# Decoder layer on one core: the experts move into a pass and a stage of their own, and PSUM becomes one pool of seven banks

## The chip, the cores and the metric

One core of one Trainium2 chip. The metric is the device time of one execution in microseconds; lower is better. The time given is the median of several executions.

## What is computed

A pre-norm decoder layer on x and ctx of shape (32, 128, 256), 32 sequences of 128 tokens with 256 channels, in float32:

```
x = x + attn(LN(x))            # 16 heads; softmax over QK' of 128 x 128, and the row sum
                               # (einsum 'neab,neax->neax') weighs V: only the sum over b counts
x = x + cross(LN(x), ctx)      # 16 heads of 16, |i - j| <= 64 masked, softmax, PV, Wo
x = x + moe(LN(x))             # 8 experts 256 x 256, router softmax, top 2:
                               # sum over the two of (x We + p) * w
```

Each projection is done to nearly float32 accuracy: weights and activations are split in a high and a low fp32r part, and three products (high·high, high·low, low·high) are summed in PSUM.

## The kernel before, in words

**Tiling and stages.** The work is cut into 16 groups (NG) of two sequences (PAIR), and a group into four stages: PROJECT (LN 1, projections q1, k1, v1), SELF (self attention, out projection, residual, LN 2), CROSS (turned ctx and h2, k2, q2, v2, cross attention) and EXPERTS (out projection of the cross attention, residual, LN 3, routing, 8 experts, output). Pass i works on group i in PROJECT, on i - 1 in SELF, on i - 2 in CROSS and on i - 3 in EXPERTS, so there are 19 passes. `pipeline` writes out the first passes, loops over the middle ones with `Fori`, and writes out the last.

**Order.** Each engine runs an order of its own, written out by hand at the end of its `iteration(i)`; engines meet at semaphores only. TensorE's order (L1368 to L1440) begins a pass with self_scores(0), turn_ctx, self_scores(1), turn_h2; the first experts_half calls stand between k1 and the first cross_scores, the others between the cross scores; turn_r is near the end. An expert tile f (0 to 7) holds two experts of one sequence: six matmuls of 512 columns (L1289), in two halves of three. VectorE adds the tiles of sequence 0 onto y with the routing weights (sum_first, L857), ScalarE scales those of sequence 1 (scale_second, L622) and GpSimd sums them (sum_second, L485). In `route` VectorE turns logits to weights in 18 small dependent steps.

**PSUM** has eight banks: `scores` two, which self and cross scores take in turn; `bank` three, shared in a fixed rotation by the turns and projections (BANK_USERS, BANK_OF), counted by three semaphores for all of them (bank_filled, bank_rounded, bank_emptied); `turned_e` one, for the turned cross weights and the even expert tiles; `attended` one, for the attention result, the logits and the odd expert tiles; `small` one.

**A unit of attention.** A self unit u: TensorE scores two heads of both sequences (L1180), VectorE takes the maxima (L785), ScalarE the four exps (L545), VectorE the reciprocal, TensorE the weights (L1198). A cross unit: scores (L1214), masked maxima by VectorE in four instructions (L835), four exps, TensorE turns them (cross_turn, L1232), ScalarE copies the even and VectorE the odd ones (L603, L844), TensorE multiplies with v2 (cross_attend, L1248).

**Transfers.** q and k are needed by head on 96 partitions, so SyncE lays them out with SBUF to SBUF transfers of 128 KB (L333): six for each of k2, q2, k1, q1, the high part after ScalarE's rounding, the low part after VectorE's. q2's and k2's landing is awaited by cross_scores(0), q1's by self_scores(0); k1 is laid in ks1_in, and VectorE copies it (L1050). SyncE's order in a pass: k2, q2, k1, spread_w (four small transfers w_row to w_tok), context, store, q1, x. The splits k_split and q_split are used by both attentions in turn: ScalarE's high_k1 and high_q1 wait for the landing of k2 and q2.

**Tail of a pass.** VectorE: add_x1 (L1018), statistics, invert_r (L1035), copy, normalize2 (L779), divide_o2 (L1042). GpSimd: deviation2 (L440, L442) and then residual1 (L445), x_in plus bias. ScalarE spreads the reciprocals (L587), TensorE turns them (turn_r, L1127, `bank<-ident,o`), ScalarE copies them (L595).

Of the kernel before, what the change touches and what calls it, by code (L numbers as in the profile page):

```python
# [21 lines left out]
F32R = mybir.dt.float32r  # L22
ACT = mybir.ActivationFunctionType
ALU = mybir.AluOpType
# [9 lines left out]
PROJECT, SELF, CROSS, EXPERTS = range(4)  # L34
STAGES = 4
# [4 lines left out]
    ("turn_ctx", CROSS, True), ("turn_h2", CROSS, True),  # L40
    ("out2", EXPERTS, False), ("k2", CROSS, True), ("q2", CROSS, True),
    ("v2", CROSS, False), ("turn_h3", EXPERTS, True), ("turn_h1", PROJECT, True),
    ("k1", PROJECT, True), ("q1", PROJECT, True), ("v1", PROJECT, False),
    ("turn_o1", SELF, True), ("out1", SELF, False), ("turn_r", CROSS, False),
]
BANKS = 3
BANK_OF = [2, 0, 1, 2, 0, 1, 2, 0, 1, 2, 0, 2, 0, 1]


def decoder_layer(nc, x, ctx, wq1, bq1, wk1, bk1, wv1, bv1, wo1, bo1,  # L50
# [20 lines left out]
    def order(i, name, rounded=False):  # L71

        users = [(n, s) for n, s, r in BANK_USERS if r or not rounded]
        at = [n for n, _ in users].index(name)
        if isinstance(i, int):
            return (sum(active(k, s) for k in range(i) for _, s in users)
                    + sum(active(i, s) for _, s in users[:at]))
        return order(FIRST, users[0][0], rounded) + len(users) * (i - FIRST) + at

    def bank_of(name):  # L80
        return BANK_OF[[n for n, _, _ in BANK_USERS].index(name)]

    def emptied_before(i, name):

        if not isinstance(i, int):
            at = [n for n, _, _ in BANK_USERS].index(name)
            back = next(k for k in range(1, len(BANK_OF) + 1) if BANK_OF[at - k] == BANK_OF[at])
            return order(i, name) - back + 1
        at = [n for n, _, _ in BANK_USERS].index(name)
        before = [(k, p) for k in range(i + 1) for p, (_, s, _) in enumerate(BANK_USERS)  # L90
                  if (k, p) < (i, at) and BANK_OF[p] == BANK_OF[at] and active(k, s)]
        return order(before[-1][0], BANK_USERS[before[-1][1]][0]) + 1 if before else 0
# [13 lines left out]
    with stack:  # L106
# [49 lines left out]
        turned_h = sb("turned_h", [P, 2, C, TOK2], F32R)  # L156
# [102 lines left out]

        block = stack.enter_context(nc.Block())  # L260


        def cross_head(u, hh):

            return 4 * (u // 2) + u % 2 + 2 * hh
# [1202 lines left out]
```

## Time and profile before

| what | us |
|---|---|
| median of 3 executions (lowest to highest) | 893.38 (891.53 to 895.54) |
| profiled execution: its own time | 891.93 |
| profiled execution: span from first to last instruction | 890.1 |
| mean granted TensorE clock, share of full speed | 0.947 |
| busy in the span: TensorE, VectorE, ScalarE, GpSimd | 731.1, 689.1, 608.4, 205.7 |

A row of the timeline reads: start, length of the group in us, engine, line, operation, out<-in, count, and in brackets the idle time of the engine before it with what ended it. Successive instructions overlap at their ends, so pieces of time are taken from start to start. SPq is SyncE issuing transfers. PE is TensorE, DVE VectorE, ACT ScalarE, POOL GpSimd.

### The profile page before, as it was taken

The page shows a single profiled execution, that of the slowest core. Times are in us where ns is not written, and L with a number is a line of the kernel's source. Part 1 is how long each engine was busy: PE and PEld are TensorE (multiplying, and loading weights), DVE is VectorE, ACT ScalarE, POOL GpSimd, SP SyncE. Part 2 cuts the span into 40 slices and gives each one's busy share as a digit, 9 for nine tenths or more (in the row PEclk, how much of TensorE's full clock was granted, in tenths as well). Part 3 has the DMA queues.
Part 4 walks back from the last instruction along what each step waited for, and adds up shares of the span by engine and source line. Part 5 has one row for each costly group of instructions (what it writes and reads, how often), then busy time and mean ns, then how long its engine had stood idle before and what let it go on. Part 6 is the DMA issues. An engine that isn't in the chain of part 4 may idle for free.

```text
span 890.1 us, 21641 instructions
## 1 busy us (share of the span) xinstructions
PE 731.1 (82%) x5954; PEld 584.6 (66%) x5954; DVE 689.1 (77%) x2517; ACT 608.4 (68%) x2592; POOL 205.7 (23%) x294
## 2 busy tenths in 40 slices
PE   1265688989897989889897979898898979897857
PEld 1255567677676767676776767676767767676635
DVE  2544588888989888888889898888888898867543
ACT  2463677778777777777787777777777877775441
POOL 5002012313232222223132322222231323121112
PEclk9765799999999999999999999999999999989798
DMA  7824838466545548374665556484746655532400
GB/s 200 119 37 60 106 62 99 75 80 97 75 81 73 67 87 90 71 93 72 82 95 73 81 74 68 86 91 71 92 73 82 94 74 83 62 35 53 42 14 12
DMA packets 79300, 68.62 MB, mean 77 GB/s; under 512 B 12952, under 2 KB 79264, under 8 KB 79264
## 3 DMA queue, kind: packets, MB, share of 16 engines
q1 hardware_dynamic: 79264, 68.20, 54.5%
q8 instruction: 15, 0.25, 0.1%
q14 instruction: 21, 0.17, 0.1%
HBM read 13.38 MB, written 4.19 MB: 20 GB/s over the span
## 4 chain that ended last, share of the span: by engine, by line
PE 44%; DMA 15%; DVE 14%; SPq 13%; issue 7%; ACT 5%; POOL 2%; DVEq 0%; POOLq 0%; ACTq 0%
DMA qs<-q_split 14%; SPq L333 12%; PE turned_e L1289 8%; PE bank L1149 8%; PE attended L1289 8%; PE turned_e L1232 5%; PE bank L1137 5%; PE scores L1214 4%; DVE h L779 2%; PE small L1198 2%; PE attended L1248 2%; DVE stats L768 2%; DVE nmax L785 1%; ACT space L545 1%; POOL rstd L442 1%
## 5 line engine op out<-in xcount | busy, mean ns | idle before, releaser
L545 ACT ACTIVATE space<-scores,nmax 128x128 f32<-128x128 f32 x1024 | 361.6, 377 | 53.3 <-DVE nmax L785 40.6
L545 ACT ACTIVATION_READ_ACCUMULATOR space<-scores,nmax 128x1 f32 x1024 | 221.8, 217 | 0.0
L835 DVE CUSTOM_DVE_ANT_0 scores<-scores,mask 128x128 f32<-128x128 f32 x512 | 132.8, 322 | 16.0 <-PE scores L1214 15.8
L1289 PE MATMUL turned_e<-w_experts,turned_h 128*128 128x512 f32 x384 | 109.6, 416 | 1.7 <-DVE space L857 1.5
L1289 PE MATMUL attended<-w_experts,turned_h 128*128 128x512 f32 x384 | 110.0, 411 | 0.0
L485 POOL TENSOR_TENSOR space<-space 128x256 f32<-128x256 f32 x112 | 82.1, 733 | 106.6 <-ACT space L622 97.4
L1232 PE MATMUL turned_e<-ident,space 128*128 128x128 f32 x512 | 82.4, 284 | 15.0 <-ACT space L603 12.9
L1180 PE MATMUL scores<-qs,ks 96*128 96x256 f32 x256 | 68.3, 353 | 31.7 <-ACT space L545 17.2
L785 DVE TENSOR_REDUCE nmax<-scores 128x4 f32<-128x512 f32 x128 | 86.7, 678 | 7.8 <-PE scores L1180 6.9
L857 DVE SCALAR_TENSOR_TENSOR space<-turned_e,r_c,space 128x256 f32<-128x256 f32 x128 | 61.9, 484 | 32.4 <-PE turned_e L1289 18.2
L1289 PEld LDWEIGHTS attended<-w_experts,turned_h 128*128 128x128 f32 x384 | 72.6, 197 | 17.6 <-issue 2.8
L1289 PEld LDWEIGHTS turned_e<-w_experts,turned_h 128*128 128x128 f32 x384 | 69.5, 196 | 17.8 <-DVE space L857 5.1
L1232 PEld LDWEIGHTS turned_e<-ident,space 128*128 128x128 f32 x512 | 54.7, 141 | 39.2 <-issue 14.5
L440 POOL TENSOR_SCALAR rstd<-moments 128x2 f32<-128x2 f32 x48 | 10.3, 215 | 286.4 <-DVE moments L772 282.9
L1137 PE MATMUL bank<-turned_in,w_k 128*128 128x256 f32 x384 | 61.8, 302 | 14.5 <-DVE turned_in L753 14.5
L1214 PE MATMUL scores<-ks,qs 96*128 96x256 f32 x256 | 61.6, 324 | 13.3 <-DMA qs<-q_split 11.2
L835 DVE DVE_READ_ACCUMULATOR2_ANT nmax<- 128x1 f32 x512 | 72.5, 142 | 0.0
L622 ACT ACTIVATE space<-attended,r_c 128x256 f32<-128x256 f32 x112 | 47.9, 471 | 33.6 <-PE attended L1289 33.6
L844 DVE COPY space<-turned_e 128x512 f32<-128x512 f32 x64 | 44.2, 690 | 34.3 <-PE turned_e L1232 34.3
L1180 PEld LDWEIGHTS scores<-qs,ks 96*128 96x128 f32 x256 | 41.7, 204 | 43.9 <-ACT space L545 22.1
L1127 PE MATMUL bank<-ident,h 128*128 128x128 f32 x192 | 32.4, 294 | 44.8 <-DVE h L779 25.5
L1137 PEld LDWEIGHTS bank<-turned_in,w_k 128*128 128x128 f32 x384 | 56.1, 207 | 19.6 <-DVE turned_in L753 18.4
(117 smaller groups left out, 1370.2 us busy)
## 6 DMA issues: line engine op xcount, KB each, us to landing
qs<-q_split SPq DMA_DIRECT2D x192, 128.0 KB, 5.9
ks_in<-k_split SPq DMA_DIRECT2D x96, 128.0 KB, 4.6
ks<-k_split SPq DMA_DIRECT2D x96, 128.0 KB, 4.5
x_in<-in_x SPq DMA_DIRECT2D x16, 256.0 KB, 2.7
c_in<-in_ctx SPq DMA_DIRECT2D x16, 256.0 KB, 2.7
out<-space SPq DMA_DIRECT2D x16, 256.0 KB, 2.7
space<-in_L_ffn_expert_weights SPq DMA_DIRECT2D x2, 1024.0 KB, 8.7
w_tok<-w_row SPq DMA_DIRECT2D x64, 4.0 KB
```

The source lines that it names most:

```text
L333: sp.dma_start(rows.bitcast(F32), split[:, part, b].bitcast(F32)).then_inc(laid[n], 16)
L485: nc.gpsimd.tensor_tensor(y[:, 1, :], y[:, 1, :], scaled[:, e % 4, :] if e else x2[:, 1, :], ALU.add)\
L545: last = nc.scalar.activation(e[:, u % SLOTS, hh, b, :], scores[:, u % 2, col:col + P], ACT.Exp, bias=nmax[:, u, hh * PAIR + b:hh * PAIR + ...
L785: nc.vector.tensor_reduce(nmax[:, u, :], scores[:, u % 2, :].rearrange("p (s a) -> p s a", a=P), AX.X, ALU.max, negate=True).then_inc(maxe ...
L835: last = nc.vector.tensor_tensor_reduce(block, block, mask[:], 1.0, MASKED, ALU.add, ALU.min, nmax2[:, u, s:s + 1])
L857: nc.vector.scalar_tensor_tensor(out=y[:, 0, :], in0=turned_e[:, (e % 2) * D:(e % 2 + 1) * D], scalar=r_c[:, 0, e:e + 1], in1=y[:, 0, :], ...
L1137: last = nc.tensor.matmul(bank[:, bank_of(name), m * TOK2:(m + 1) * TOK2], weights[:, wp, c, m * P:(m + 1) * P], turned[:, xp, c, :], star ...
L1149: last = nc.tensor.matmul(bank[:, bank_of(name), b * D:(b + 1) * D], turned[:, xp, c, b * TOK:(b + 1) * TOK], weights[:, wp, b, c, :] if l ...
L1180: last = nc.tensor.matmul(scores[:, u % 2, hh * TOK2:(hh + 1) * TOK2], ks1[:, e, :], qs1[:, :, :, t:t + 8], start=True, stop=True)
L1214: last = nc.tensor.matmul(scores[:, u % 2, hh * TOK2:(hh + 1) * TOK2], qs2[:, e, :], ks2[:, :, e, :], start=True, stop=True)
L1232: last = nc.tensor.transpose(turned_e[:, col:col + P], e2[:, u % SLOTS, hh, b, :], ident[:])
L1289: last = nc.tensor.matmul((turned_e, attended)[f % 2][:], turned_h[:, xp, c, b * TOK:(b + 1) * TOK], WE[:, wp, c, col:col + 2 * D], start= ...
```

## The change

The stage EXPERTS is split in two. ROUTE is the fourth stage (out projection, residual, LN 3, turned h3, logits, routing, and the base y = x2 + bias for both sequences). EXPERTS is a fifth, one pass later, and does nothing but the 16 expert halves, the sums and the store; it reads the turned h3 from a tile of its own, turned_h3. So there are 20 passes. The orders of all five engines are rewritten: TensorE begins a pass with the 16 halves, with turn_ctx, self_scores(0), self_scores(1), turn_h2 and the first part of o2 between them. PSUM is one pool of seven banks (and `small`). Each of 48 values per pass, the single score units, turned units and expert tiles too, has its bank in BANK_USERS, and TensorE waits for the value that held the bank before (freed_before); filled, rounded and emptied have a semaphore for each name. Room for turned_h3 comes from three instead of four slots for the exps, and from `space` cut to 5632; the raw expert weights are loaded in four transfers, one of them into v2_flat, which is cleared afterwards.

The diff, cut to its core ("..." where lines are left out):

```diff
-PROJECT, SELF, CROSS, EXPERTS = range(4)
-STAGES = 4
+PROJECT, SELF, CROSS, ROUTE, EXPERTS = range(5)
+STAGES = 5
...
+BANK_USERS = [
+    ("f0", EXPERTS, 4), ("turn_ctx", CROSS, 1), ("f1", EXPERTS, 3), ("f2", EXPERTS, 6), ("f3", EXPERTS, 2),
+    ("s0", SELF, 5), ("s1", SELF, 0), ("f4", EXPERTS, 3), ("f5", EXPERTS, 1), ("turn_h2", CROSS, 4),
+    ("f6", EXPERTS, 2), ("f7", EXPERTS, 4), ("o2", ROUTE, 6), ("k2", CROSS, 3), ("s2", SELF, 4),
+    ("q2", CROSS, 2), ("s3", SELF, 5), ("s4", SELF, 3), ("s5", SELF, 1), ("v2", CROSS, 0),
+    ("turn_h3", ROUTE, 4), ("s6", SELF, 6), ("turn_h1", PROJECT, 5), ("logits", ROUTE, 2), ("s7", SELF, 4),
+    ("k1", PROJECT, 0), ("q1", PROJECT, 6), ("c0", CROSS, 3), ("c1", CROSS, 5), ("c2", CROSS, 4),
+    ("t0", CROSS, 1), ("c3", CROSS, 0), ("c4", CROSS, 2), ("t1", CROSS, 3), ("v1", PROJECT, 1),
+    ("t2", CROSS, 5), ("c5", CROSS, 4), ("attended", CROSS, 6), ("c6", CROSS, 0), ("t3", CROSS, 3),
+    ("turn_o1", SELF, 2), ("t4", CROSS, 5), ("c7", CROSS, 1), ("t5", CROSS, 3), ("o1", SELF, 4),
+    ("t6", CROSS, 2), ("t7", CROSS, 1), ("turn_r", CROSS, 2),
 ]
...
+    def freed_before(i, name):
+
+        at = [n for n, _, _ in BANK_USERS].index(name)
         if not isinstance(i, int):
+            back = next(k for k in range(1, len(BANK_USERS) + 1) if BANK_USERS[at - k][2] == BANK_OF[name])
+            return freed(i if back <= at else i - 1, BANK_USERS[at - back][0])
...
# SyncE, one pass
+                load_context()
                 lay_k2()
                 lay_q2()
+                store()
+                spread_w()
                 lay_k1()
-                spread_w()
-                load_context()
-                store()
                 lay_q1()
                 load_x()
# GpSimd, one pass
+                deviation1()
+                sum_second()
                 deviation3()
-                deviation1()
+                weigh_v()
                 residual2()
-                sum_second()
-                weigh_v()
+                residual1()
+                clear_v2()
                 deviation2()
-                residual1()
# ScalarE
+                def base():
+
+                    if active(i, ROUTE):
+                        act.wait_ge(routed, gr + 1)
+                        wait(act, stored, 16 * gr)
+                        for b in range(PAIR):
+                            last = nc.scalar.activation(y[:, b, :], x2[:, b, :], ACT.Identity, bias=r_bias[:, b:b + 1])
+                        last.then_inc(base_ready, 1)
...
 high_ctx()
 high_o2()
+scale_second(0)
+scale_second(1)
+self_exps(0)
 high_h2()
+scale_second(2)
+scale_second(3)
+self_exps(1)
 high_k2()
 self_exps(2)
 high_q2()
...
 copy_r()
+base()
```

The new orders of VectorE and TensorE in one pass, as lists of their calls:

```
VectorE, one pass of the new order
sum_first(0), low_o2, self_max(0), low_ctx, self_max(1), statistics1, low_h2, sum_first(1), sum_first(2),
sum_first(3), add_x2, self_invert(0), self_max(2), self_invert(1), low_k2, normalize3, self_max(3),
self_max(4), low_q2, ..., route, cross_max(0), self_invert(6), self_invert(7), cross_max(1), copy_w_row,
low_k1, cross_max(2), cross_max(3), cross_max(4), low_q1, copy_turned(1), cross_max(5), cross_max(6),
add_v1, copy_turned(3), low_o1, cross_max(7), copy_turned(5), split_later, lay_k1, invert_r,
copy_turned(7), add_x1, divide_o2, normalize2
TensorE, one pass of the new order
experts_half(0), experts_half(1), turn_ctx, experts_half(2) ... experts_half(6), self_scores(0),
experts_half(7), self_scores(1), experts_half(8), (9), (10), turn_h2, experts_half(11) ... (14),
project_out2(0), experts_half(15), project_out2(1), project_k2(0), project_k2(1), self_scores(2),
project_q2(0), project_q2(1), self_weights(0), self_scores(3), (4), (5), project_v2(0), self_weights(1),
turn_h3, self_weights(2), self_scores(6), project_v2(1), turn_h1, route, self_scores(7),
self_weights(3), (4), project_k1(0), (1), project_q1(0), (1), cross_scores(0), cross_scores(1),
self_weights(5), (6), (7), cross_scores(2), cross_turn(0), cross_scores(3), (4), cross_turn(1),
project_v1(0), cross_turn(2), cross_scores(5), cross_attend(0), project_v1(1), cross_scores(6),
cross_turn(3), turn_o1, cross_attend(1), cross_turn(4), turn_router, cross_scores(7), cross_attend(2),
(3), cross_turn(5), project_out1(0), (1), cross_attend(4), (5), cross_turn(6), (7), cross_attend(6),
(7), turn_r
```

## Rows read from the trace of the kernel before

**Rows 1.** Busy time in a steady pass: length, PE, PEld, DVE, ACT, POOL, clock, DMA, GB/s

```profile
421.90:470.90 49.00, 43.65 (x373) 34.93 (x373) 42.15 (x157) 37.22 (x161) 12.21 (x17) 1.00 0.60 81
```

**Rows 2.** TensorE in order of time, 396 to 471 us

```profile
397.09 1.56 PE L1289 MATMUL turned_e<-w_experts,turned_h 128*128 128x512 f32 x6
...
398.49 1.56 PE L1289 MATMUL attended<-w_experts,turned_h 128*128 128x512 f32 x6
...
420.24 0.65 PE L1127 MATMUL bank<-ident,o 128*128 128x128 f32 x4 [0.66 <-ACT o L587]
...
424.91 1.60 PE L1149 MATMUL bank<-w_o,turned_o 128*128 128x256 f32 x12
...
426.63 0.88 PE L1137 MATMUL bank<-turned_in,w_k 128*128 128x256 f32 x6
...
444.32 0.49 PE L1214 MATMUL scores<-ks,qs 96*128 96x256 f32 x2 [0.49 <-DMA qs<-q_split]
...
469.32 0.65 PE L1127 MATMUL bank<-ident,o 128*128 128x128 f32 x4 [0.66 <-ACT o L587]
```

**Rows 3.** SyncE's issues in order of time, the same passes

```profile
428.62 3.90 SPq L333 DMA_DIRECT2D ks<-k_split  x6
...
432.79 3.85 SPq L333 DMA_DIRECT2D qs<-q_split  x6
...
455.65 2.73 SPq L387 DMA_DIRECT2D w_tok<-w_row  x4
```

**Rows 4.** Stretches of 2 us with the DMA share, columns as in rows 1

```profile
430.00:432.00 2.00, 1.38 (x11) 1.16 (x10) 2.00 (x5) 2.00 (x11) 1.92 (x3) 1.00 0.93 172
...
442.00:444.00 2.00, 1.83 (x13) 1.35 (x11) 1.41 (x10) 0.41 (x3) 0.00 (x0) 1.00 0.26 25
```

**Rows 5.** TensorE in order of time, the first and last passes

```profile
103.55 0.79 PE L1214 MATMUL scores<-ks,qs 96*128 96x256 f32 x2 [2.76 <-DMA qs<-q_split]
...
125.90 0.66 PE L1127 MATMUL bank<-ident,o 128*128 128x128 f32 x4 [0.52 <-ACT o L587]
...
149.92 0.50 PE L1214 MATMUL scores<-ks,qs 96*128 96x256 f32 x2 [0.61 <-DMA qs<-q_split]
...
738.11 0.50 PE L1214 MATMUL scores<-ks,qs 96*128 96x256 f32 x2 [0.38 <-DMA qs<-q_split]
...
832.83 0.74 PE L1214 MATMUL scores<-ks,qs 96*128 96x256 f32 x4 [2.17 <-DMA qs<-q_split]
...
855.37 0.62 PE L1127 MATMUL bank<-ident,o 128*128 128x128 f32 x4
...
864.70 1.11 PE L1127 MATMUL bank<-ident,h 128*128 128x128 f32 x4 [3.94 <-DVE h L779]
```

**Rows 6.** Who waited for whom in 421.9 to 470.9: total, times, longest

```profile
PE bank L1127 <- DVE q_split L761: 1.4, 1, 1.4
```

**Rows 7.** Groups of VectorE instructions by line, 421.9 to 471: busy, mean ns

```profile
L835 DVE CUSTOM_DVE_ANT_0 scores<-scores,mask 128x128 f32<-128x128 f32 x32 | 8.3, 322 | 0.3 <-PE scores L1214 0.3
...
L844 DVE COPY space<-turned_e 128x512 f32<-128x512 f32 x4 | 2.8, 690 | 2.1 <-PE turned_e L1232 2.1
...
L761 DVE SCALAR_TENSOR_TENSOR k_split<-bank,bcol,k_split 128x256 fp32r<-128x256 f32 x4 | 1.7, 474 | 0.0
...
L1050 DVE CAST ks<-ks_in 96x2048 fp32r<-96x2048 f32 x1 | 1.2, 1212 | 0.0
...
L753 DVE TENSOR_TENSOR turned_o<-bank,turned_o 128x512 fp32r<-128x512 f32 x1 | 0.7, 691 | 0.3 <-ACT turned_o L527 0.3
```

**Rows 8.** GpSimd in order of time, tail of a pass

```profile
420.38 1.27 POOL L445 TENSOR_TENSOR x_o<-x_in,brow 128x512 f32<-128x512 f32 x1
```

**Rows 9.** Stretches with TensorE's granted clock, columns as in rows 1

```profile
860.80:864.70 3.90, 0.00 (x0) 0.00 (x1) 2.43 (x7) 0.00 (x0) 0.92 (x2) 0.98 0.00 0
...
864.70:875.00 10.30, 8.89 (x28) 7.07 (x28) 4.34 (x24) 1.24 (x6) 0.00 (x0) 0.51 0.01 2
...
103.50:112.00 8.50, 6.35 (x40) 4.52 (x41) 5.30 (x38) 5.29 (x27) 0.00 (x0) 0.50 0.63 69
```

More of the change, by code:

```diff
@@ L83, in emptied_before @@
-    def emptied_before(i, name):
-        if not isinstance(i, int):
[L86 to L92, printed above, removed]
+    STAGE_OF = {n: stage for n, stage, _ in BANK_USERS}
@@ new lines, in decoder_layer, with nth, freed @@
+    BANK_OF = {n: k for n, _, k in BANK_USERS}
+    def nth(i, name):
+        return i - STAGE_OF[name] + 1
+    def bank_of(name):
+        return BANK_OF[name]
+    def freed(i, name):
+        g = i - STAGE_OF[name]
+        unit = int(name[1:]) if name[1:].isdigit() else 0
+        if name in emptied:
+            return emptied[name], g + 1
+        if name == "attended":
+            return o2_divided, g + 1
+        if name == "logits":
+            return r_exped, g + 1
+        if name[0] == "s":
+            return self_exped, UNITS * g + unit + 1
+        if name[0] == "c":
+            return cross_exped, UNITS * g + unit + 1
+        if name[0] == "t":
+            return (e2_by_act, e2_by_dve)[unit % 2], UNITS // 2 * g + unit // 2 + 1
+        return (first_summed, second_scaled)[unit % 2], EX * g + 2 * (unit // 2 + 1)
@@ new lines, in freed_before @@
+    def freed_before(i, name):
+        at = [n for n, _, _ in BANK_USERS].index(name)
+        if not isinstance(i, int):
+            back = next(k for k in range(1, len(BANK_USERS) + 1) if BANK_USERS[at - k][2] == BANK_OF[name])
+            return freed(i if back <= at else i - 1, BANK_USERS[at - back][0])
+        before = [(k, p) for k in range(i + 1) for p, (_, stage, to) in enumerate(BANK_USERS)
+                  if (k, p) < (i, at) and to == BANK_OF[name] and active(k, stage)]
+        return freed(before[-1][0], BANK_USERS[before[-1][1]][0]) if before else (r_exped, 0)
@@ L235, in decoder_layer @@
         x_loaded, c_loaded, stored = sem("x_loaded"), sem("c_loaded"), sem("stored")
-        bank_filled, bank_rounded, bank_emptied = sem("bank_filled"), sem("bank_rounded"), sem("bank_emptied")
+        turned_names = ["turn_ctx", "turn_h1", "turn_o1", "turn_h2", "turn_h3"]
+        filled = {n: sem(f"filled_{n}") for n in turned_names + ["turn_r"] + names}
+        rounded = {n: sem(f"rounded_{n}") for n in turned_names + list(b_dram)}
+        emptied = {n: sem(f"emptied_{n}") for n in turned_names + names}
+        o2_divided = sem("o2_divided")
         ln_stats = [sem(f"ln_stats{k + 1}") for k in range(3)]
@@ L537, in high_biased, with exps @@
                                                 bias=bcol[:, B_AT[name], c:c + 1])
-                last.then_inc(bank_rounded, 1)
-            def exps(maxed, exped, g, u, nmax, e, total, sign):
+                last.then_inc(rounded[name], 1)
+            def exps(maxed, exped, g, u, nmax, e, total, sign, scores):
                 act.wait_ge(maxed, UNITS * g + u + 1)
@@ L843, in copy_turned @@
                         wait(dve, cross_attended, UNITS * gc + u - 1)
[L844 removed]
+                        nc.vector.tensor_copy(e2_t[:, 1].rearrange("p h b a -> p (h b a)"), bank[:, bank_of(f"t{u}"), :])\
                             .then_inc(e2_by_dve, 1)
@@ L1179, in self_scores @@
                         t = 8 * e
-                        last = nc.tensor.matmul(scores[:, u % 2, hh * TOK2:(hh + 1) * TOK2],
+                        last = nc.tensor.matmul(bank[:, bank_of(f"s{u}"), hh * TOK2:(hh + 1) * TOK2],
                                                 ks1[:, e, :], qs1[:, :, :, t:t + 8], start=True, stop=True)
```

491 lines of the change are left out of this document (231 added, 260 removed).

## The prediction

> **What bounds the kernel now.** I read the busy times of one steady pass first. In 49 us TensorE is busy 43.7, VectorE 42.2, ScalarE 37.2 [rows 1]: no engine is full, and something else sets the length. The chain of waits, followed through one pass, goes each time through the transfer of q_split; TensorE's and SyncE's instructions in time show how [rows 2, 3]. The key and query rows of the cross attention are laid out by twelve SyncE transfers; the first is issued at 428.62 [rows 3], the first cross scores start at 444.32 [rows 2], released by the last. That is 15.7 us. The stretches of 2 us [rows 4] show why it can't be shorter: the DMA engines are saturated (share 0.93 in the first, still 0.26 in the last) from 430 to about 442.5, twelve transfers of 128 KB at roughly 1.1 us each. So a pass is a loop with three pieces:
> - A, from the first cross scores to turn_r, the transposes of the reciprocals: 444.32 to 469.32, 25.0 us [rows 2];
> - B, from turn_r to the first of the twelve issues: 420.24 to 428.62, 8.4 us [rows 2, 3];
> - C, the landing, 15.7 us.
> They add up to 49.1; twelve loops from 149.92 to 738.11 give 49.02 each [rows 5]. TensorE waited only 0.49 us for the landing, so before the change work and landing end together.
>
> Waits of TensorE for a bank of PSUM are visible too, but small, the largest 1.4 per pass at the turn of h1 [rows 6].
>
> **The change, piece by piece.** The change adds no matmul and takes none away. It moves the 16 expert halves. Before, the first four lay in C and twelve in A; now all 16 lie in B, between turn_r and the projection k2.
>
> *Piece A becomes shorter, down to VectorE.* The experts leave it and the single bank of the transposed weights becomes several, so the alternation of ScalarE and VectorE copies no longer waits on one bank. What VectorE still has to do between the first cross maxima and its last copy: masked maxima 8.3, four copies 2.8, one low half of k and one of q (half of 1.7 for k, q the same), the k copy 1.2, the low half of the turned o 0.7, one bias add of the same size 0.7 [rows 7], small reciprocals and w_row about 0.5: 15.9 by busy times, about 15 since each starts some 0.1 before its forerunner's recorded end. The first scores (0.5) and the last attend step (0.6) are added: at least 16.1. Waits on top, followed in the new order: the k copy now waits for its landing, because SyncE sends w_row first (w_row about 3.0 after the first scores, its four issues 2.7 [rows 3], first k issue at 6.1, six landings saturated at 1.1 each after 1.7 of start, so 14.7, where VectorE arrives at 14.1) 0.6; the low half of turned o behind ScalarE 0.3; the copy behind the last transposes 0.2. A = 17.2, where it was 25.0.
>
> *Piece B becomes longer by the experts, and TensorE sets it.* Six matmuls of an expert take 1.40 (397.09 to 398.49) [rows 2], a half 0.70, so 16 halves 11.2. Between turn_r and the second half of k2 stand also turn_r itself, turn_ctx and turn_h2 (about 0.4 each), two score units (0.3 each), o2 (424.91 to 426.63 less one score unit, 1.4) and the first half of k2 (0.7): 3.9. From the start of k2's second half to the first issue, 426.63 to 428.62, 2.0 [rows 2, 3]. B = 11.2 + 3.9 + 2.0 = 17.1, where it was 8.4. I find no bank on which TensorE stands here: the scaling of f1 (bank of f4), low_ctx (f5) and low_h2 (f7) come in time by 0.5 or more. What the old order exposed here, the wait for normalized h2 and for turned ctx and o2, is now covered by the experts; if that cover is gone, it returns as 1 to 2 us.
>
> *Piece C stays.* The same twelve transfers on the same queue: 15.7. What hid it is thinner. From k2's second half to the first cross scores TensorE had 17.7 us [rows 2], four expert halves (2.8) among it; these leave and the second half of q1 (0.7) comes in. So 2.1 us less work stands under an unchanged landing, and with the old waits of that stretch (1 to 2 us) the new idle time before the first cross scores is 3 to 5 us, on VectorE too, which has nothing but the cross maxima next.
>
> The new loop is 17.2 + 17.1 + 15.7 = 50.0 us against 49.02. At its least (A 16.1) it is 48.9, which is no gain either. That is the whole argument: what A gives, B takes.
>
> *Smaller parts.* residual1 now runs ahead of deviation2 on GpSimd and both wait for x1: its 1.27 us [rows 8] delay normalize2, and VectorE idles about as long; hidden, since turn_h2 stands behind eleven expert halves (7.7 us). Three exp slots instead of four: ScalarE is never three units ahead of the transposes in this walk, 0. One more ScalarE base per pass, 0.5, in front of high_ctx and under the experts, 0. The store is moved behind q2's issues and lands before the next w_row, 0. The waits per value replace waits on a common count, 0 where the same instruction comes last. If the experts didn't cover them, these would cost 1.3, 0.5 and 0.5 per pass.
>
> *The ends* [rows 5]. Start to first cross scores: 103.55. The first k copy moves behind the split of the expert weights (about +2), the w_row transfers move ahead of k1's (about -2, less what residual1 adds): +0.4 taken, between -3 and +3. The next loop (103.55 to 149.92, 46.4) has no experts any more: A 18.5 (part of it at a low clock), B 9.0 (as before, with the 0.6 that residual1 adds), C 15.7, so 43.2 and -3.2. Twelve loops at +0.98: +11.8. The two after them, 738.11 to 832.83, 94.7: now 49.9, and 48.4 without the self attention's vector work: +3.6. The tail was 57.3 (832.83 to the end). Now: A 16 (832.83 to 855.37 before, 22.5); then the experts of the group before ahead of o2, 0.4 + 11.2 + 1.6 = 13.2 to its end; then 3.9 without TensorE work, as before [rows 9]; then the 25.4 from 864.70 to the end, less 3.7, since the first four expert tiles are ready when the routing is, and route finds a faster TensorE: 54.8, so -2.5. Sum: 0.4 - 3.2 + 11.8 + 3.6 - 2.5 = +10.1. The profiled execution took 891.93 (span 890.1), 1.5 below the median 893.38 of three; on the median I forecast 903.5, rounded to 904.
>
> **Rivals.**
> 1. *The floor everywhere, no change.* If A reaches 16.1 in each of 15 loops, the sum falls by 1.1 x 15 = 16.5: 887. If half of the waits that I count stay: 895. For it: seven banks take every serial wait out of A. Against: the copies, the maxima and the exps still hand to each other through three engines. Chance 0.22 for 886 to 898.
> 2. *The landing is not in the loop any more, clearly faster.* If TensorE's waits (49.0 less 43.7 busy [rows 1]) were the bound and four of the five microseconds went, a loop took 45: 893.4 - 12 x 4 - 2 = 843. Against it: for that the twelve transfers would have to start 5 us earlier relative to the first cross scores, and k2 is moved later, not earlier. Chance 0.11.
> The Trainium skill, Perfetto Trace Analysis (Identifying Performance Opportunities), holds that a gap which repeats on the engine that ought to be saturated can mean that SBUF or PSUM has run out. By that rule the seven banks would give this rival's time; this trace agrees that such gaps repeat, the largest 1.4 us a pass, but not that they end the loop.
> 3. *The clock falls, clearly slower.* After TensorE has stood still for 3.9 us (860.80 to 864.70), its granted clock falls from 0.98 to 0.51 (2.4 to 1.2 GHz); after a stop of 2.8 before the first cross scores of the third pass the next 8.5 us ran at 0.50, and A took 22.4 without any expert (103.55 to 125.90) [rows 5, 9]. The new stop of 3 to 5 us comes right before the first cross scores. If it halves the clock in every pass, A grows by 1.5 to 3 us: 12 x 2.2 more, 904 + 26 = 930. Against it: the experts ahead load TensorE fully. It decides if the clock falls at this stop in most passes. Chance 0.22.
> The Trainium skill, TensorE: Matmul & The Clock Gate (HAM oscillation), describes this for kernels that wait for a DMA in every tile: each wait puts the clock down again. Before the change no steady pass shows it.
> 4. *The change doesn't do what it says*: TensorE might find a bank not free and the experts come no earlier than before. Then the pass keeps its 49 us; this is inside rival 1.
>
> **How the numbers follow.** The forecast case (loops of 49.6 to 51) has 0.45, 898 to 918; rival 1 0.22, rival 2 0.11, rival 3 0.22. About 0.5% is what a measurement of this kernel can tell from no change, 889 to 898. Slower: 0.45 + 0.22, less 0.01; faster: rival 2 and a quarter of rival 1, 0.17; within: the rest, 0.17. The range leaves out most of rival 2 and the far end of rival 3: 872 to 934.
>
> **What the profile will show.** Right: the wait of the first cross scores on the q_split transfer grows from 0.5 to 3 to 5 us per pass, the start of cross scores to turn_r is near 17, turn_r to the first k issue near 17, issue to first cross scores 15.7, and the c0 to c0 distance near 50. The waits of turned_e on copies and of the scores on exps nearly vanish. Wrong: a landing below 15, a loop under 48, or A above 19 with the clock at full speed. If A is long at half clock, rival 3 is right; if TensorE waits for banks in B, piece B was undersized.

## The result and the profile after

The kernel after takes 914.12 us in the median of four runs (913.3 to 917.3), the kernel before 894.46 in the median of four. The ratio is 1.0225 with a 95% interval of 1.018 to 1.027: slower by 20 us. The profiled execution has a span of 915.5 us, 25.4 above the 890.1 of before. That is more than 20 because the profiled execution of after was the longest of its four, 3.1 above their median, and that of before lay 2.5 below the median of its own. The page of after, engine shares, the granted clock in 40 slices, and the head of the chain that ended last:

```profile
span 915.5 us, 21093 instructions
...
PE 750.9 (82%) x5954; PEld 620.5 (68%) x5954; DVE 657.0 (72%) x2519; ACT 607.9 (66%) x2610; POOL 206.7 (23%) x294
...
PEclk9577887989899898989899897979798997969597
...
PE 40%; DMA 22%; SPq 18%; issue 6%; DVE 6%; ACT 6%; POOL 0%; DVEq 0%; ACTq 0%; POOLq 0%
...
L1251 PE MATMUL bank<-ks,qs 96*128 96x256 f32 x256 | 73.4, 405 | 71.5 <-DMA qs<-q_split 70.4
```

DMA transfers and SyncE's issues of them make up 40% of the chain, and the last row says where: the cross scores (L1251) wait 70.4 us in all for the transfer of q_split, in 16 passes: 3.9 to 4.0 in each steady one, where a steady pass of before showed 0.49 [rows 2]. One steady pass, TensorE in order of time:

```profile
449.69 0.74 PE L1251 MATMUL bank<-ks,qs 96*128 96x256 f32 x4 [3.95 <-DMA qs<-q_split]
...
467.68 0.66 PE L1168 MATMUL bank<-ident,o 128*128 128x128 f32 x4
468.10 1.64 PE L1316 MATMUL bank<-w_experts,turned_h 128*128 128x512 f32 x6
...
482.29 1.59 PE L1178 MATMUL bank<-turned_in,w_k 128*128 128x256 f32 x12
...
494.92 1.68 PE L1178 MATMUL bank<-turned_in,w_q 128*128 128x256 f32 x12
500.57 0.74 PE L1251 MATMUL bank<-ks,qs 96*128 96x256 f32 x4 [3.97 <-DMA qs<-q_split]
```

and SyncE's issues of the same pass:

```profile
485.06 3.81 SPq L363 DMA_DIRECT2D ks<-k_split  x6
489.06 3.79 SPq L363 DMA_DIRECT2D qs<-q_split  x6
```

These answer to [rows 2, 3]. A, first cross scores to turn_r, is 467.68 - 449.69 = 18.0 (it was 25.0). B, turn_r to the first issue, is 485.06 - 467.68 = 17.4 (8.4). C, issue to the next cross scores, is 500.57 - 485.06 = 15.5 (15.7). The loop is 50.9. All experts stand between turn_r and k2, without a wait for a bank. TensorE then runs out of work at 496.6 and stands for 3.97.

What this stop does to the clock stands in the stretches that follow (columns as in [rows 1]: length, busy time and count of PE, PEld, DVE, ACT and POOL, granted clock, DMA share, GB/s):

```profile
449.69:452.19 2.50, 1.72 (x24) 1.27 (x28) 1.80 (x15) 1.48 (x6) 0.00 (x0) 0.69 0.00 0
452.19:454.69 2.50, 2.50 (x21) 2.01 (x12) 2.27 (x14) 2.50 (x15) 0.00 (x0) 0.50 0.01 1
454.69:457.19 2.50, 2.50 (x14) 2.50 (x13) 2.47 (x19) 2.50 (x14) 0.00 (x0) 0.50 0.06 6
457.19:459.69 2.50, 2.50 (x26) 2.17 (x25) 2.23 (x11) 2.50 (x14) 2.29 (x2) 0.95 0.77 146
```

Behind the stop the granted clock is 0.50 (1.2 instead of 2.4 GHz) for some six microseconds of A. Before the change it is 1.00 in every stretch of that piece in a steady pass.

Where the 25.4 us of span between the two profiled executions come from, each against the forecast:

| stretch | before | after | change | forecast |
|---|---|---|---|---|
| start to first cross scores | 103.55 | 93.36 | -10.2 | +0.4 |
| the next loop | 46.37 | 44.50 | -1.9 | -3.2 |
| twelve loops | 588.2 | 618.3 | +30.1 | +11.8 |
| the two loops after them | 94.7 | 101.5 | +6.7 | +3.6 |
| last cross scores to the end | 57.3 | 57.9 | +0.6 | -2.5 |

The twelve loops average A 18.4, B 17.6, C 15.5, against 17.2, 17.1, 15.7 in the forecast. So A gave 6.6 us and B took 9.2: the halves went in full into B, where TensorE works through them one after another, but A couldn't shrink by as much as left it, and C kept its length although four halves left it too.

B is 17.4 in ten of the twelve loops and 18.9 in two, and the trace shows the half clock there too. In these two TensorE waits 1.47 and 1.43 us at the end of A, and the first six expert matmuls take 2.91 and 2.81 instead of 1.64 (in the pass between them it waits 1.54 and they take 1.65):

```profile
156.60 0.43 PE L1279 MATMUL bank<-space,v 128*32 128x128 f32 x8 [1.47 <-DVE space L881]
...
157.64 2.91 PE L1316 MATMUL bank<-w_experts,turned_h 128*128 128x512 f32 x6
```

```profile
153.00:156.00 3.00, 1.88 (x32) 1.17 (x24) 1.48 (x3) 1.11 (x5) 0.00 (x0) 1.00 1.15 110
...
158.00:160.00 2.00, 2.00 (x6) 1.51 (x6) 0.94 (x3) 1.39 (x3) 1.85 (x3) 0.50 0.17 22
```

### The profile page after: what moved, and what is told of

It reads as the page before. It is cut to its first block, busy times and chain, and to the rows that moved or that the text cites. A ratio compares the mean times of both kernels' runs of the same rounds, so it can differ in the third digit from the quotient of the medians.

```text
span 915.5 us, 21093 instructions
## 1 busy us (share of the span) xinstructions
PE 750.9 (82%) x5954; PEld 620.5 (68%) x5954; DVE 657.0 (72%) x2519; ACT 607.9 (66%) x2610; POOL 206.7 (23%) x294
## 4 chain that ended last, share of the span: by engine, by line
PE 40%; DMA 22%; SPq 18%; issue 6%; DVE 6%; ACT 6%; POOL 0%; DVEq 0%; ACTq 0%; POOLq 0%
PE bank L1316 20%; DMA qs<-q_split 16%; SPq L363 15%; DMA ks_in<-k_split 5%; PE bank L1190 4%; ACT space L583 4%; PE bank L1251 3%; PE bank L1263 3%; PE bank L1168 3%; SPq L417 3%; PE bank L1279 2%; DVE bank L872 2%; PE small L1237 2%; ACT k_split L574 1%; PE bank L1178 1%
## 5 line engine op out<-in xcount | busy, mean ns | idle before, releaser
L583 ACT ACTIVATE space<-bank,nmax 128x128 f32<-128x128 f32 x1024 | 363.2, 395 | 63.6 <-DVE nmax L872 37.7
L583 ACT ACTIVATION_READ_ACCUMULATOR space<-bank,nmax 128x1 f32 x1024 | 240.1, 235 | 0.0
L1316 PE MATMUL bank<-w_experts,turned_h 128*128 128x512 f32 x768 | 201.4, 407 | 0.0
L872 DVE CUSTOM_DVE_ANT_0 bank<-bank,mask 128x128 f32<-128x128 f32 x512 | 132.3, 324 | 75.5 <-PE bank L1251 74.2
L1316 PEld LDWEIGHTS bank<-w_experts,turned_h 128*128 128x128 f32 x768 | 141.9, 193 | 28.2
L1251 PE MATMUL bank<-ks,qs 96*128 96x256 f32 x256 | 73.4, 405 | 71.5 <-DMA qs<-q_split 70.4
L1251 PEld LDWEIGHTS bank<-ks,qs 96*128 96x128 f32 x256 | 52.2, 269 | 85.7 <-DMA qs<-q_split 73.6
L823 DVE TENSOR_REDUCE nmax<-bank 128x4 f32<-128x512 f32 x128 | 85.6, 680 | 19.9 <-PE bank L1219 19.9
L1263 PE MATMUL bank<-ident,space 128*128 128x128 f32 x512 | 95.6, 324 | 3.4 <-ACT space L583 3.2
L1263 PEld LDWEIGHTS bank<-ident,space 128*128 128x128 f32 x512 | 69.8, 166 | 15.4 <-issue 9.9
L1237 PE MATMUL small<-space,rsum 128*32 128x128 f32 x1024 | 58.5, 334 | 13.4 <-DVE rsum L863 13.3
L1190 PE MATMUL bank<-w_v,turned_in 128*128 128x256 f32 x384 | 65.2, 311 | 0.0
```

The costliest lines, as they stand in the source:

```text
L583: last = nc.scalar.activation(e[:, u % SLOTS, hh, b, :], scores[:, col:col + P], ACT.Exp, bias=nmax[:, u, hh * PAIR + b:hh * PAIR + b + 1] ...
L823: nc.vector.tensor_reduce(nmax[:, u, :], scores.rearrange("p (s a) -> p s a", a=P), AX.X, ALU.max, negate=True).then_inc(maxed, 1)
L872: last = nc.vector.tensor_tensor_reduce(block, block, mask[:], 1.0, MASKED, ALU.add, ALU.min, nmax2[:, u, s:s + 1])
L1190: last = nc.tensor.matmul(bank[:, bank_of(name), b * D:(b + 1) * D], turned[:, xp, c, b * TOK:(b + 1) * TOK], weights[:, wp, b, c, :] if l ...
L1237: last = nc.tensor.matmul(w_sum[tile:tile + BLOCK, :], rsum1[:, at:at + BLOCK], e1[:, u % SLOTS, hh, b, :], start=(u == 0), stop=(u == UNI ...
L1251: last = nc.tensor.matmul(bank[:, bank_of(f"c{u}"), hh * TOK2:(hh + 1) * TOK2], qs2[:, e, :], ks2[:, :, e, :], start=True, stop=True)
```

## The experiments

Each ran beside the kernel before on the same chip. The chips differ from run to run; the kernel before took 893.9 to 894.5 us in the median on each of them.

### 1. Keep TensorE busy through the stop

32 products of 256 columns go into the bank of the first cross unit, which overwrites them; they only fill time.

```diff
                 project_q1(1)
+                keep_busy()      # 32 x matmul(bank of c0, W["q1"][:, 0, 0, 0:P], turned_in[:, 0, 0, :])
                 cross_scores(0)
```

> The changed kernel, and in each pass 32 extra matmuls of 256 columns between the second half of q1 and the first cross scores, into the bank that the first cross scores overwrite; they fill the stop of 3.95 us before the landing. Theory (the clock falls at this stop and costs A 0.8 us and now and then 1.5 in B): the granted clock stays at 1.0 through the steady passes, A goes from 18.0-18.3 to 17.2, loops from 51.0-51.2 to 50.2, the total from 914 to about 900 (12 loops with 0.9, and two early ones with 2.5). Rival (the clock costs nothing, A is set by VectorE, ScalarE and the k copy): A stays 18, the total stays at 914.

Measured: 902.7 us (901.5 to 907.0), ratio to before 1.011 (1.005 to 1.018). Time and trace of this run:

```profile
487.72 3.21 PE L1294 MATMUL bank<-turned_in,w_q 128*128 128x256 f32 x26
491.19 0.74 PE L1251 MATMUL bank<-ks,qs 96*128 96x256 f32 x4 [0.26 <-DMA qs<-q_split]
```

```profile
487.70:491.20 3.50, 3.24 (x29) 3.04 (x27) 0.52 (x5) 0.03 (x1) 0.00 (x0) 1.00 0.98 133
491.20:494.70 3.50, 2.28 (x31) 1.47 (x32) 2.81 (x21) 2.48 (x12) 0.00 (x0) 1.00 0.00 0
494.70:500.00 5.30, 4.63 (x38) 3.71 (x39) 5.30 (x35) 5.30 (x31) 1.57 (x2) 1.00 0.23 51
```

The clock stays at 1.00 where it was 0.50, A is 17.6 in the steady passes instead of 18.0 to 18.3, C is still 15.5. Work that computes nothing makes the kernel 11 us faster in the median. Over the twelve loops of the two traces the difference is 9.8: 8.5 in A and 1.7 in B, less 0.3 in C. B of 18.9 comes once here instead of twice, again with a wait of 1.63 at the end of A and 2.91 for the first six expert matmuls, so this run doesn't take all of the half clock away. The start is 2.6 shorter too, but the first extra products come only right before the first cross scores, so they can't be the cause of that; kernels with the same start differ by such amounts (runs 6, 7 and 9). The loop at full clock is 50.5: above before's 49.0, and near the forecast's 50.0. A and the loop stayed 0.4 and 0.3 above what was expected of this run.

In A of this run TensorE is busy 14.7 us, VectorE 15.4 and ScalarE 15.3:

```profile
491.19:508.86 17.67, 14.67 (x165) 10.93 (x165) 15.40 (x80) 15.25 (x72) 2.30 (x2) 1.00 0.65 74
```

TensorE is the least loaded of the three; which of the other two holds A at 17.6 no run here separates.

### 2 and 3. Half the bytes of the cross attention's landing

In the loop's passes the k2 and q2 transfers move only the even heads, in the kernel after and in the kernel before; the odd heads of the cross attention are then scored with old data. The twelve issues stay.

```diff
-                    sp.dma_start(rows.bitcast(F32), split[:, part, b].bitcast(F32)).then_inc(laid[n], 16)
+                    source = split[:, part, b]               # half: k2 and q2, in the loop's passes
+                    if half: rows, source = rows[:, 0:HEADS:2], source[:, 0:1]
+                    sp.dma_start(rows.bitcast(F32), source.bitcast(F32)).then_inc(laid[n], 16)
```

> The changed kernel, but in the loop's passes the twelve transfers of k2 and q2 move only the eight even heads, half of the bytes; the other heads keep old data. Theory (the landing sets the loop of the changed kernel, 4 us of stop in front of the first cross scores): C falls from 15.5 to 12 or 13, where VectorE's route and ScalarE's exps end last, the loops in question from 51 to 48 or less, the total by 11 x 3 = 33 or more, with a little more from the clock. Rival (something else ends last in B + C, the landing is hidden anyway): the loops fall by less than 1 us.

> The kernel before with the same cut: k2's and q2's transfers move half of the bytes in the loop's passes. Theory (before, work and landing end together: TensorE waits only 0.5 us): the loops fall by 0.5 to 1.2 us, from 49.0 to about 48.2, the total by 6 to 14 us. Rival (the landing as such is the bound in both kernels): they fall as much as in the changed kernel, by 3 us or more.

Measured: after with half the bytes 871.5 us (ratio to before 0.975, 0.969 to 0.981), C 11.4 instead of 15.5, loop 47.0. Before with half the bytes 888.6 (0.994, 0.990 to 0.999), C 15.05, loop 48.4. The same cut gives 3.9 to 4.2 us a loop after the change and 0.6 before it. So the landing sets the length of after's pass; before, the work over it ended almost with it. Neither kernel waits for a transfer at the cross scores in these passes, so their C is what the work over the landing takes: 15.05 before, 11.4 after. The change took 3.6 us out from over the landing, of which the four expert halves are 2.8. In the kernel after with half the bytes no stop stands before the cross scores, yet A is 18.3; its stretches show the clock:

```profile
519.90:523.50 3.60, 2.06 (x32) 1.26 (x30) 3.34 (x29) 2.41 (x11) 0.00 (x0) 1.00 0.00 0
523.50:529.50 6.00, 5.57 (x39) 5.21 (x39) 5.95 (x37) 6.00 (x35) 1.73 (x2) 0.72 0.22 50
```

TensorE is busy 2.06 us of the first 3.6 of A, with one wait of 1.53, and the clock falls behind that to a mean of 0.72. So it falls in A without the 4 us stop too, later and for less long. That the thin start of A, now without experts, puts it down is the nearest reading but is not shown: in run 1 TensorE was busy 2.28 of the first 3.5 us of A and the clock stayed at 1.00.

### 4. k2 ahead of the last ten halves, q2 ahead of the last eight

```diff
+                k2 and turn_h2 behind E5; q2 behind E7; o2 behind E11
-                turn_h2 behind E10; o2 behind E14 and E15; k2 and q2 behind E15 and o2
```

(E0 to E15 are the expert halves. Banks and ScalarE's and VectorE's orders are fitted to it.)

> The changed kernel with k2, turn_h2 and q2 moved ahead of the last ten expert halves, and o2 after them: turn_ctx, six halves, k2, turn_h2, two halves, q2, eight halves with o2 between. Banks given out anew, ScalarE's and VectorE's orders fitted. Theory (cost of the change is that all experts stand ahead of k2, so that nothing covers the landing): B falls from 17.4 to about 8, the stop before the first cross scores goes, the pass is then bound by the engines' own work, loops of 45 to 47, the total 845 to 870, faster than both kernels. Rival (the experts in a pass of their own cost elsewhere, in banks or in ScalarE's queue): loops stay at 49 to 51.

Measured: 952.9 us, ratio 1.065 (1.059 to 1.071). It missed the expected range by 83 us. B is 7.9 as expected and A 17.5 in most passes, but C is 29.3 in most loops, for loops of 54.8, and 23.9 and 24.0 in two, for loops of 49.3. What it waited for, TensorE in order of time and the stretch behind it:

```profile
464.38 1.11 PE L1190 MATMUL bank<-ident,h 128*128 128x128 f32 x4 [2.90 <-DVE h L839]
```

```profile
464.00:476.50 12.50, 12.12 (x71) 10.88 (x72) 8.81 (x33) 7.67 (x39) 0.00 (x0) 0.50 0.05 16
```

The landing is over (DMA share 0.05). The stop is on the way to the routing: the turn of h3 waits for VectorE's normalized h, and this waits for GpSimd, whose deviation of x2 stands behind the sums of the expert tiles. GpSimd is at the last of these only when ScalarE has scaled its tile:

```profile
457.71 0.25 DVE L832 BATCH_NORM_AGGREGATE moments<-stats 128x2 f32<-128x6 f32 x2 [0.15 <-DVE stats L828]
...
460.98 1.59 POOL L538 TENSOR_TENSOR space<-space 128x256 f32<-128x256 f32 x2 [2.39 <-ACT space L677]
...
463.58 0.74 DVE L839 TENSOR_SCALAR h<-x,moments,rstd 128x256 f32<-128x256 f32 x2 [2.82 <-POOL rstd L492]
```

Then the clock is at 0.50 for the 12.5 us that follow. What this costs is shown by the next pass, which has the same stop, 2.86, and stays at full clock:

```profile
519.08 0.66 PE L1190 MATMUL bank<-ident,h 128*128 128x128 f32 x4 [2.86 <-DVE h L839]
```

```profile
519.08:527.05 7.97, 7.97 (x80) 7.24 (x81) 7.36 (x26) 7.03 (x38) 0.00 (x0) 1.00 0.02 7
```

From this turn to the cross scores it takes 8.0 us, in the pass before 13.3. So the half clock costs 5.4 us where TensorE sets the pace, and even the passes without it make loops of 49.3 and not 45 to 47. What made C long was not the transfers but the order behind them. A stop of 2.9 us was followed by the half clock in most passes and not in all.

### 5. k2 ahead of nine halves, the rest spread out

```diff
-                E0 E1 ctx E2..E6 s0 E7 s1 E8..E10 h2 E11..E14 o2a E15 o2b k2a k2b s2 q2a q2b w0 s3 s4 s5 ...
+                E0..E3 ctx E4 s0 E5 h2 E6 k2a k2b s1 E7..E9 s2 E10..E13 o2a E14 s3 E15 o2b q2a q2b w0 s4 ...
```

(E: expert halves, s and w: scores and weights of the self units. ScalarE's and VectorE's orders and all banks are new too.)

> The kernel after, with k2 ahead of the last nine expert halves and of o2, as in the fourth run, but with the first four self units, q2 and the exponentials spread between the halves instead of behind them, and banks given anew. Theory (the landing needs 15.5 us from the first k issue, TensorE's own work from turn_r to c0 is 17.4 + 15.5 - 4.0 = 28.9, and the early k2 was no gain only because the self units ran as a chain behind it): B = 17.4 - 9 x 0.71 - 1.4 = 9.6, C = 28.9 - 9.6 = 19.3 without a stop before c0, A 17.6 to 18.0, so the loop is 46.5 to 46.9 instead of 51.0 and the whole 850 to 862 us; the clock stays full, since the 4 us stop is gone. Rival (the route and the self units end the pass whatever the order, as in the fourth run): loop 49 to 55, whole 900 to 950. Rival (the clock falls all the same): loop 48, whole 870 to 880.

Measured: 887.9 us (887.5 to 888.8), ratio 0.991 (0.988 to 0.994): below both kernels, though by under 1% against before, and 26 us above the expected range of the theory. B + C = 10.9 + 17.35 = 28.3 is near the expected 28.9, with B 1.3 longer and C 1.9 shorter than the theory had them. A is the miss: 20.9 to 21.5 instead of 17.6 to 18.0. TensorE at the start of A, and the stretches:

```profile
480.54 0.64 PE L1273 MATMUL bank<-ks,qs 96*128 96x256 f32 x4
481.11 0.43 PE L1259 MATMUL small<-space,rsum 128*32 128x128 f32 x8
483.97 0.64 PE L1259 MATMUL small<-space,rsum 128*32 128x128 f32 x16 [2.44 <-DVE rsum L885]
485.96 0.80 PE L1273 MATMUL bank<-ks,qs 96*128 96x256 f32 x2 [1.34 <-DVE k_split L821]
```

```profile
480.00:486.00 6.00, 2.22 (x35) 1.55 (x34) 5.41 (x37) 4.99 (x25) 0.00 (x0) 0.95 0.00 1
486.00:492.00 6.00, 6.00 (x30) 5.57 (x30) 4.53 (x27) 5.09 (x30) 2.28 (x2) 0.50 0.41 69
```

No stop stands before the cross scores any more, but VectorE is still in the routing when they are ready (its first cross maximum starts at 482.78), TensorE waits 2.44 and 1.34 behind it, and then runs six microseconds at 0.50. The stop moved to the other side of the cross scores. The expectation had taken the clock to stay full since the 4 us stop was gone; its second rival named the fall.

### 6, 7 and 9. Where the shorter start comes from

Run 6 is before with GpSimd's wait for the biases moved from ahead of its loop to the first residual add. Run 9 is run 6 with VectorE's split of the later weights ahead of the k1 copy. Run 7 is after with SyncE's w transfers behind k1's again.

```diff
 run 6:  -            pool.wait_ge(bias_in, 4 * 16)                 # ahead of the loop
         +                        pool.wait_ge(bias_in, 4 * 16)     # in residual1, first pass
 run 9:                   copy_w_row()
         +                split_later()
                          lay_k1()
                          ...
                          copy_turned(7)
         -                split_later()
 run 7:  -                spread_w()
                          lay_k1()
         +                spread_w()
                          lay_q1()
```

> The kernel before, with nothing changed but GpSimd's wait for the biases, moved from ahead of its loop to the first residual add, as the change has it. Theory (this wait holds the first deviation and so the first k1, and is 3.7 of the 10.2 us that the start became shorter): first k issue at 20.5 instead of 24.2, first c0 3 to 4 us earlier, at 100, the loops as before, 889 to 890 us against 893. Rival (the first k copy waits for the landing of the weights' transfers anyway): first c0 at 103 to 104, 893.

> The kernel of the sixth run (before, with the bias wait moved), and VectorE's split of the later weights ahead of the k1 copy, as the change has it, instead of behind the last copies of its pass. Theory (the split fills VectorE's wait for k1's landing, 9.4 us in the sixth run, and the start of after is shorter by this, not by the bias wait): first maximum of a self unit near 39 instead of 46.6, first c0 at 94 to 96 instead of 102.6, loops unchanged at 49.0, whole 884 to 887 us against 893. Rival (the experts' weights, laid in the same stretch, end the start): first c0 at 100 or later, whole 890 to 893.

> The kernel after, with nothing changed but SyncE's order in a pass: the four w transfers behind the k1 transfers again, as before the change. Theory (w ahead of k1 brings turn_o1 of the first passes forward and costs the k copy up to 0.9 us a pass): first w_tok issue near 58 instead of 53.2 and first c0 1 to 4 us later than 93.4; in the steady pass the wait of the k copy (0.89) goes, but turn_o1 comes 4 us later in A, so A grows by 1 to 3 us: 925 to 950 us. Rival (w has slack): A as before at 18.1, whole 912 to 917 us.

| kernel | first k1 issue | first self maximum | first cross scores | median us |
|---|---|---|---|---|
| before | 24.16 | 44.08 | 103.55 | 894 |
| run 6 | 20.53 | 43.40 | 102.63 | 893.8, ratio 0.9995 (0.997 to 1.002) |
| run 9 | 20.49 | 36.83 | 95.16 | 889.6, ratio 0.993 (0.990 to 0.996) |
| run 7 | 20.76 | 38.47 | 95.30 | 914.1 (one run) |
| after | 20.48 | 38.98 | 93.36 | 914.1 |

(The expectations of runs 6 and 9 took 46.6 for the first maximum; that row is the third.)

VectorE's k1 copy in before and in run 6, and the DMA engines while it waited in run 6:

```profile
33.16 1.22 DVE L1050 CAST ks<-ks_in 96x2048 fp32r<-96x2048 f32 x1 [5.95 <-DMA ks_in<-k_split]
```

```profile
32.49 1.22 DVE L1051 CAST ks<-ks_in 96x2048 fp32r<-96x2048 f32 x1 [9.42 <-DMA ks_in<-k_split]
```

```profile
20.00:26.00 6.00, 3.06 (x24) 2.70 (x23) 1.75 (x4) 5.13 (x12) 0.00 (x0) 1.00 1.12 297
26.00:32.00 6.00, 0.00 (x0) 0.00 (x0) 0.00 (x0) 4.04 (x3) 0.00 (x0) 0.57 1.16 140
```

How far such times can be compared is shown by kernels whose start is the same: before and run 3 reach the first cross scores at 103.55 and 102.08, after and run 2 at 93.36 and 91.92, and run 1, which is the same up to there, at 90.72. So a start moves by 1.5 to 2.6 us by itself.

Run 6 went to its rival. The k1 transfers are issued 3.6 us earlier and the copy comes only 0.7 earlier, while the DMA engines are full (the weights are loaded in this time); VectorE only waits longer (9.42 instead of 5.95). Even the 0.7 may be nothing: in run 3, with the wait for the biases where it was, the copy is at 32.43. Run 9 went to its theory for the start, with the median 2.6 above the range given: with the split in that wait, the cross scores come 7.5 earlier. Of the 10.2 us only these 7.5 are shown; the 0.9 between before and run 6 (the bias wait) and the 1.9 between run 7 and after (the w transfers) are within what the same start moves by itself. In run 7's steady passes the 0.9 us wait of the k copy is gone, A stays at 18.0 to 18.3 and the loop at 50.9 to 51.3: its rival for the loop. The w transfers have slack there on both sides.

### 8. The residual add behind the second deviation

```diff
                 residual2()
-                residual1()
                 clear_v2()
                 deviation2()
+                residual1()
```

> The kernel after, with nothing changed but GpSimd's order: the residual add with o1's bias behind the second deviation again, as before the change. Theory (the 1.27 us add is hidden): normalize2 waits on its rstd as it did (1.4 us) or up to 0.1 us less, loop 50.9 to 51.1, whole 912 to 917 us. Rival (the add stands in the way of the deviation): that wait is 0.3 to 1.3 us shorter in every pass, and the first expert sum and self maximum behind it come forward, loop 50.0, whole 900 us.

Measured: 913.1 us in one run, steady loops 51.1 to 51.2. VectorE's normalize2 waits for GpSimd 0.58 here, where after shows 1.39:

```profile
518.27 1.70 DVE L817 TENSOR_SCALAR h<-x,moments,rstd 128x256 f32<-128x256 f32 x2 [0.58 <-POOL rstd L470]
```

The rival was right that the add lengthens this wait, by 0.8 us; the theory was right that nothing comes of it, since the loop keeps its length.

### 10. Run 5 with TensorE kept busy behind the first cross unit

Eighteen products of 256 columns into the second cross unit's bank, ahead of that unit.

```diff
                 cross_scores(0)
+                keep_busy()      # 18 x matmul(bank of c1, W["q1"][:, 0, 0, 0:P], turned_in[:, 0, 0, :])
                 cross_scores(1)
```

> The kernel of the fifth run, with 18 further products of 256 columns between the first and the second cross unit (into the second's bank, overwritten by it), where TensorE stands 2.4 + 1.3 us and its granted clock is 0.50 for the 6 us that follow. Theory (the half clock there costs up to 3 us of each pass, since TensorE is what the pass waits for): A 19 to 20 instead of 21.2, loop 47.5 to 48.5 instead of 49.5, whole 862 to 874 us against 887.9. Rival (VectorE's route and ScalarE's exponentials, not the clock, set A): A 21 to 22, whole 886 to 895 us.

Measured: 883.7 us (881.8 to 885.5), ratio to before 0.988 (0.986 to 0.990), the fastest kernel here that computes the whole layer, but 10 us above the expected range. The ratio's interval overlaps that of run 5 (0.988 to 0.994), so the gain over run 5 rests on the traces: A is 19.8 to 20.5 (it was 20.9 to 21.5), so filling this stop gives about 1 us a pass and not up to 3. Two of three loops are 48.0 to 48.8. In every third C is 18.85 instead of 17.35 and the loop 49.9. That is the clock again, with no stop before it:

```profile
360.00:377.86 17.86, 17.86 (x140) 15.19 (x139) 15.32 (x39) 12.91 (x58) 7.72 (x12) 1.00 0.60 78
377.86:382.81 4.95, 4.95 (x34) 4.51 (x34) 3.99 (x23) 3.41 (x21) 0.00 (x0) 0.66 0.63 88
```

TensorE is busy without a gap for 17.86 us at full clock, and then the granted clock is 0.66 in the last five microseconds before the cross scores; the k1 projections take 2.50 there and 1.65 in the next pass. Why it falls there no run shows. What is left of A over 17.6 is, by the waits above, VectorE's routing; no run takes it away.

## Why the prediction was right and where it was wrong

The sign, the mechanism and the range (872 to 934) held: slower, since B takes what A gives and C stays. The size did not: 20 us instead of 10. The step that failed is the sum of the loop, which was worked out at full clock although it contains a stop of 3 to 5 us before the cross scores, and, in it, the term A = 17.2, which is 17.6 even at full clock. That the error is no larger is luck: in the profiled executions the stretches from the first cross scores on missed by 26 (1.3, 18.3, 3.1 and 3.1 in the table) and the start by 10.6 the other way. Piece by piece:

- **C, the landing, 15.7.** Right: 15.5, and runs 2 and 3 show that it sets the loop after the change and that before the work over it ended only 0.6 earlier.
- **B = 11.2 + 3.9 + 2.0 = 17.1.** Near: 17.4 in nearly all passes, no wait for a bank, and 18.9 in two of the first, where the first six expert matmuls run at half clock. TensorE waits nowhere in it, so the cover that the experts give to turned ctx, h2 and o2 holds; that of residual1 is shown by run 8.
- **A = 17.2.** Mis-sized in two ways. At full clock A is 17.6 (run 1), with VectorE busy 15.4 of it where "about 15" was taken; that VectorE alone sets it is not shown, since ScalarE is busy 15.3. The other 0.4 to 0.7 in steady passes, more in the first three of the twelve (19.1 to 19.2), is the half clock. The working for the k copy doesn't add up either: 6.1 + 1.7 + 6 x 1.1 is 14.4 and not 14.7. The copy did wait (0.9 to 1.2 us, 0.6 forecast), but run 7 takes this wait away and A keeps its length.
- **The clock had been set aside as a rival** instead of being a term of the forecast. The stop of 3 to 5 us was forecast and came at 4.0, and [rows 9] showed already that a stop of 2.8 or 3.9 is followed by 0.50. The two were not alternatives: the forecast case contains the stop, so it contained the clock. Rival 3 was right in what happens and too high in price: 0.8 us a pass and 11 us in all, not 2.2 and 26. VectorE and ScalarE are busier in A than TensorE, and that this is why the price is low is argued from the busy times; run 4, where TensorE works without a gap behind the stop, paid 5.4 us for the same half clock. The Trainium skill, TensorE: Matmul & The Clock Gate (HAM oscillation), which describes a clock that falls at each wait for a DMA, agrees with this trace: 0.50 in the steady passes behind 4 us of waiting. Waits alone don't tell when it falls, though: in run 4 the same stop was followed by either level, and in run 10 it fell behind 17.86 us without a gap.
- **Twelve loops +11.8.** Measured +30.1. Of the 18.3 between them, A is 14.5 (12 x 1.2), B 6.3 (12 x 0.5) and C -2.4. Run 1 puts 9.8 of the loops' time down to the clock, from one trace of each kernel. In the single traces of runs 7 and 8, with nearly the same steady passes, the twelve loops take 613.5 and 616.5 instead of 618.3.
- **Start +0.4, between -3 and +3.** Wrong by 10.6, outside its own bounds, and this hid part of the loop's miss. The step said that the k copy moves behind the split of the weights and that this costs 2. It overlooked that VectorE idled 5.95 us there, waiting for the landing, and 9.42 once the biases' wait was gone. The split filled idle time (run 9, -7.5). The -2 taken for the w transfers is neither shown nor refuted: run 7 differs from after by 1.9, within what a start moves by itself.
- **Tail -2.5.** Measured +0.6. turn_r to the turn of h3 came as forecast (17.2 against 13.2 + 3.9). A was 17.6 instead of 16, at half clock from its start on, and the stretch behind h3 took 23.1 instead of 21.7. The waits before the two stretches:

```profile
857.64 1.65 PE L1251 MATMUL bank<-ks,qs 96*128 96x256 f32 x6 [8.31 <-DMA qs<-q_split]
...
892.44 1.11 PE L1168 MATMUL bank<-ident,h 128*128 128x128 f32 x4 [3.93 <-DVE h L817]
```

- **Rival 1, the floor at A = 16.1**, was not reached: 17.6 even at full clock. **Rival 2**, the loop freed from the landing, did not come about. Runs 2 and 5 free it, by half the bytes and by an earlier k2, and even then the loop is 47.0 and 49.2 to 49.8, not 45. So pooled banks could not have given that time: TensorE's waits for banks were not what ended the loop.

Still open: what puts the clock down in every third pass of run 10 and spares two passes of run 4, and which of VectorE and ScalarE holds A at 17.6.

## What to carry to other kernels

A transfer in the loop is hidden by the work that stands between its issue and its use. When the transfer has a fixed length and already ends last, work that moves from behind the use to ahead of the issue leaves the engine's total the same and lengthens the pass, unless the stretch behind the use shrinks by as much: count what stands over the transfer, and what else holds that stretch, before and after. Where such a sum forecasts a stop, price the clock behind that stop in the same sum, in full where TensorE sets the pace and only in part where other engines are as busy. At a start-up, look for an engine's idle time before costing a block that is moved into it, and compare the starts of two identical kernels before reading a microsecond out of them.

## What the runs showed of the hardware

- The half clock isn't tied to a full stop: in run 2 TensorE was busy 2.06 of 3.6 us with one wait of 1.53, and the next six ran at a mean of 0.72. In run 10 it was busy for 17.86 us without a gap at 1.00, and the next five ran at 0.66, in every third pass.
- The same stop can be followed by either level: in run 4 TensorE stood 2.90 us and ran at 0.50 behind it, and 2.86 us in the next pass and ran at 1.00. The stretch behind took 13.3 and 8.0 us.
- Fill work paid in both places where it was tried: 32 products (3.9 us) ahead of the cross scores, where TensorE stood for 4.0, took 914.1 to 902.7 us; 18 of them (2.3 us) in run 5's stop of 2.4 took A down by about 1 us a pass (887.9 to 883.7).
- Issuing six transfers 3.6 us earlier into full DMA engines (share 1.12 to 1.16) brought their landing forward by 0.7 us at most.
